# Projection units, LayerNorm statistics and column sums put at other places of a transformer layer

**Profiler page.** One profiled execution on the slowest core, in us unless ns is written; L12 is line 12 of the kernel. 1 busy time (PEld: TensorE's weight loads), 2 busy tenths in 40 slices (PEclk: granted clock), 3 DMA queues, 4 the chain that ended last, 5 costly groups with the idle time before them and its releaser, 6 DMA issues.

```text
span 5716.4 us, 60077 instructions; the slowest of 8 cores (5638.3 to 5716.4 us)
## 1 busy us (share of the span) xinstructions
PE 4727.8 (83%) x21072; PEld 1986.3 (35%) x21072; DVE 1894.9 (33%) x2777; ACT 1065.9 (19%) x1266; POOL 1998.5 (35%) x3784
## 2 busy tenths in 40 slices
PE   4678898844768868853999989999899998999998
PEld 2233333311222222221444434444344443444433
DVE  4655541254544433422333212332123322133200
ACT  1200000122436657731111100111001110011000
POOL 1011111001221111122565545664456555466443
PEclk8789999856878879986999999999999999999987
DMA  4233334113443444344555556655566557565454
GB/s 92 73 63 57 58 58 59 44 38 77 100 102 86 91 97 89 91 79 128 148 148 147 151 149 167 152 150 146 148 163 160 148 133 186 130 156 148 121 144 116
DMA packets 768745, 656.39 MB, mean 115 GB/s; under 512 B 266416, under 2 KB 731456, under 8 KB 764224
## 3 DMA queue, kind: packets, MB, share of 16 engines
q0 software_dynamic: 522592, 503.77, 38.2%
q1 hardware_dynamic: 245856, 148.78, 10.0%
HBM read 446.53 MB, written 58.98 MB: 88 GB/s over the span
## 4 chain that ended last, share of the span: by engine, by line
PE 47%; DMA 3%; DVE 2%; issue 1%; SPq 0%; ACT 0%; POOL 0%; DVEq 0%; ACTq 0%; POOLq 0%
PE pu L798 15%; PE pg L798 15%; PE pu L887 8%; PE pg L887 7%; DMA x1b<-x_scr 3%; PE psh L846 1%; DVE outst L913 1%; PE psh L754 0%; POOL wgub L97 0%; PE ptp L739 0%; SPq L97 0%; DVE outst L909 0%; DVE stats L198 0%; ACT xn2tok L210 0%; DVE xn2f L744 0%
## 5 line engine op out<-in xcount | busy, mean ns | idle before, releaser
L798 PE MATMUL pg<-xn2f,wgub 128*128 128x512 bf16 x4096 | 908.9, 383 | 31.4 <-DVE outst L913 15.8
L798 PE MATMUL pu<-xn2f,wgub 128*128 128x512 bf16 x4096 | 895.6, 379 | 0.3 <-DMA wgub<-wu_t 0.2
L292 PE MATMUL pq<-wbuf,xnf 128*128 128x512 bf16 x3072 | 743.5, 398 | 79.8 <-DVE xnf L278 43.1
L97 POOL DMA_DIRECT2D wgub<-wd_t x1024 | 540.8, 609 | 625.8 <-PE pu L887 471.1
L97 POOL DMA_DIRECT2D wgub<-wg_t x1024 | 540.8, 601 | 445.3 <-PE pg L798 397.5
L97 POOL DMA_DIRECT2D wgub<-wu_t x1024 | 540.9, 603 | 338.3 <-PE pu L798 300.1
L798 PEld LDWEIGHTS pg<-xn2f,wgub 128*128 128x128 bf16 x4096 | 403.3, 99 | 527.4 <-issue 56.0
L798 PEld LDWEIGHTS pu<-xn2f,wgub 128*128 128x128 bf16 x4096 | 400.5, 98 | 485.2 <-issue 6.1
L518 PE MATMUL oA<-ebAB,vbuf 128*65 128x512 bf16 (+3 forms) x640 | 250.5, 391 | 340.7 <-DVE oc L544 179.1
L505 ACT ACTIVATE ebAB<-sAB,consts 128x1024 bf16<-128x1024 f32 x384 | 446.9, 1202 | 445.5 <-PE sAB L489 439.2
L887 PE MATMUL pg<-wgub,h_sb 128*128 128x512 bf16 x2048 | 491.4, 401 | 33.5 <-DVE outst L913 32.7
(11 more groups left out here) (91 smaller groups left out, 3536.7 us busy)
## 6 DMA issues: line engine op xcount, KB each, us to landing
wgub<-wg_t POOLq DMA_DIRECT2D x1024, 128.0 KB, 2.4
wgub<-wu_t POOLq DMA_DIRECT2D x1024, 128.0 KB, 2.5
wgub<-wd_t POOLq DMA_DIRECT2D x1024, 128.0 KB, 2.5
wobuf<-wout POOLq DMA_DIRECT2D x256, 128.0 KB, 7.7
wbuf<-wqkv POOLq DMA_DIRECT2D x192, 128.0 KB, 8.4
xbuf<-x SPq DMA_DIRECT2D x16, 1024.0 KB, 5.3
xresb<-x POOLq DMA_DIRECT2D x64, 256.0 KB, 3.4
x_scr<-o1st POOLq DMA_DIRECT2D x64, 256.0 KB, 2.7
```

Source lines behind the costliest of these rows:

```text
L97: return emit(e, lambda eng, o=out_ap, i=in_ap: eng.dma_start(o, i), ctr)
L292: emit("tensor", lambda e, d=dcc, t=tt, w=wslot, p=par: e.matmul(pq[p][:, :], xnf[:, d, t * P:(t + 1) * P], wbuf[:, w, d, :], start=(d == ...
L798: mmv = emit("tensor", lambda e, d=dcc, i=icl, s=slot, ps=ps: e.matmul(ps[:, :], wgub[:, s, d, i * P:(i + 1) * P], xn2f[:, d, :], start=(d ...
```

**Old kernel.**

- time, median of 2 runs: 5699.15 us (5693.41 to 5704.9)
- profiled execution: its time, and the span of the slowest core: 5718.0 us, 5716.4 us
- spans of the eight cores: 5638.3 to 5716.4 us
- busy: TensorE, VectorE, ScalarE, GpSimd: 83%, 33%, 19%, 35%
- TensorE, gate and up products (L798): 1804.4 us busy, 8192 matmuls
- TensorE, down projection (L887): 969.0 us busy, 4096 matmuls
- TensorE, output projection (L625): 281.1 us busy, 160.3 us idle before it
- TensorE waits for `attnout<-stg` over the whole span: 119.8 us, 4 waits
- stretch 2640 to 2712 us: TensorE busy: 15.6 us of 72, granted clock 0.54

**Computes.**

```python
# per core: x is one [2048, 2048] sequence, float32; LN = layernorm without gain
h   = LN(x)
qkv = h @ Wqkv + b_qkv                  # 32 heads of 64, rotary on 32 dims of q, k
s   = (q @ k.T) / 8                     # causal mask: -10000 above the diagonal
x1  = x + softmax(s) @ v @ Wout + b_out
h2  = LN(x1)
g   = h2 @ ((gate_w - 128) * gate_scale[:, None]).T    # 8192 wide, 8-bit weights
u   = h2 @ ((up_w   - 128) * up_scale[:, None]).T
out = x1 + (silu(g) * u) @ ((down_w - 128) * down_scale[:, None]).T
```

**Change tried.** The three LayerNorm buffers and `ln2_stats` move ahead of stage A, so that they exist in stage B and in stage C. The statistics of the first two token tiles are emitted at the end of stage B, and the loads wait for the stores of query group 0. The first pair of projection units goes into head pair 2, the second into head pair 3, and one unit into each after that. In stage C the first four tiles' statistics and transposes are interleaved in another order; for later blocks the transposes of tile 2 move from column group 2 to 1, and `emit_hs` from behind column group 2's evictions to ahead of column group 3's.

```diff
--- before.py
+++ after.py
@@ -158,6 +158,9 @@
     C_NEG4 = consts[:, 4:5]
     C_NEG128 = consts[:, 5:6]
     stats = stack.enter_context(nc.sbuf_tensor("stats", [P, 32], F32))
+    x1buf = stack.enter_context(nc.sbuf_tensor("x1buf", [P, 2, DM], F32))
+    sq2 = stack.enter_context(nc.sbuf_tensor("sq2", [P, DM], F32))
+    xn2tok = stack.enter_context(nc.sbuf_tensor("xn2tok", [P, 2, DM], BF16))
 
     emit("vector", lambda e: e.memset(ones_sb[:, :], 1.0), ev)
     for col, val in ((0, 1.0 / DM), (1, 1e-5), (2, -1.0), (3, 0.125),
@@ -210,6 +213,26 @@
         xn_done = emit("scalar", lambda e: e.activation(
             xn_out, xb, AF.Identity, bias=NMI, scale=ISTD), es)
         return xn_done
+
+    x1_rel = [None, None]
+    ln_state = {}
+    xn2tok_rel = [None, None]
+
+    def ln2_stats(tg, ts, st_wait=None):
+        par = ts % 2
+        tt = tg * 4 + ts
+        rwait("sync", x1_rel[par])
+        if st_wait is not None:
+            wait("sync", stx1[0], st_wait[0])
+            wait("sync", stx1[1], st_wait[1])
+        lv = dma("sync", x1buf[:, par, :], x1_scr[tt * P:(tt + 1) * P, :],
+                 ldx1[par])
+        wait("vector", ldx1[par], lv)
+        wait("scalar", ldx1[par], lv)
+        rwait("scalar", xn2tok_rel[par])
+        ln_state[(tg, ts)] = emit_ln(
+            x1buf[:, par, :], sq2[:, :], par, xn2tok[:, par, :])
+        x1_rel[par] = (es, ln_state[(tg, ts)])
 
     with contextlib.ExitStack() as sa:
         xnf = sa.enter_context(nc.sbuf_tensor("xnf", [P, DC, T], BF16))
@@ -427,6 +450,7 @@
         xres_rel = [None, None]
         o1st_rel = [None, None]
         units_done = {-2: 0, -1: 0}
+        ux1_done = {}
         wout_units = []
         wo_ld = [0, 0]
 
@@ -529,7 +553,8 @@
                     av_q.append(av_emit)
                     if len(av_q) >= 2:
                         av_q.pop(0)()
-                    if wout_units and kt == 2:
+                    if wout_units and fc >= 2 and (
+                            kt == 2 or (kt == 3 and fc in (2, 3))):
                         wout_units.pop(0)()
                 while av_q:
                     av_q.pop(0)()
@@ -657,12 +682,15 @@
                 if u == 15:
                     wo_rel[1] = (mm, mm.n)
                     units_done[qg] = mm.n
+                    ux1_done[qg] = (stx1[0].n, stx1[1].n)
 
             wout_units = [
                 (lambda u=u, f=wout_unit: f(u=u)) for u in range(16)]
             if qg == NQG - 1:
                 while wout_units:
                     wout_units.pop(0)()
+        ln2_stats(0, 0, st_wait=ux1_done[0])
+        ln2_stats(0, 1, st_wait=ux1_done[0])
         B_CTRS = [mm, ev, es] + stx1 + sth2
         flush()
 
@@ -671,9 +699,6 @@
         return nc
     with contextlib.ExitStack() as sc:
         xn2f = sc.enter_context(nc.sbuf_tensor("xn2f", [P, DC, 512], BF16))
-        x1buf = sc.enter_context(nc.sbuf_tensor("x1buf", [P, 2, DM], F32))
-        sq2 = sc.enter_context(nc.sbuf_tensor("sq2", [P, DM], F32))
-        xn2tok = sc.enter_context(nc.sbuf_tensor("xn2tok", [P, 2, DM], BF16))
         wgub = sc.enter_context(nc.sbuf_tensor("wgub", [P, 2, DC, 512], BF16))
         wdb = wgub
         h_sb = sc.enter_context(nc.sbuf_tensor("h_sb", [P, 64, 512], BF16))
@@ -693,7 +718,6 @@
 
         barrier(B_CTRS)
 
-        x1_rel = [None, None]
         psT_rel2 = [None, None]
         gu_rel = [None, None]
         gu_ld = [0, 0]
@@ -710,21 +734,6 @@
 
         guf_prev = [0]
         lnhs = {}
-        ln_state = {}
-        xn2tok_rel = [None, None]
-
-        def ln2_stats(tg, ts):
-            par = ts % 2
-            tt = tg * 4 + ts
-            rwait("sync", x1_rel[par])
-            lv = dma("sync", x1buf[:, par, :], x1_scr[tt * P:(tt + 1) * P, :],
-                     ldx1[par])
-            wait("vector", ldx1[par], lv)
-            wait("scalar", ldx1[par], lv)
-            rwait("scalar", xn2tok_rel[par])
-            ln_state[(tg, ts)] = emit_ln(
-                x1buf[:, par, :], sq2[:, :], par, xn2tok[:, par, :])
-            x1_rel[par] = (es, ln_state[(tg, ts)])
 
         def ln2_tp(tg, ts):
             par = ts % 2
@@ -761,9 +770,12 @@
                 hsr[:, :], psh[:, :], AF.Identity, scale=C_NEG128), es)
             lnhs[tg] = (xn2_ev, hs_es)
 
-        for ts in range(4):
-            ln2_stats(0, ts)
-            ln2_tp(0, ts)
+        ln2_tp(0, 0)
+        ln2_stats(0, 2)
+        ln2_tp(0, 1)
+        ln2_stats(0, 3)
+        ln2_tp(0, 2)
+        ln2_tp(0, 3)
         emit_hs(0)
         gu_prefetched = [False]
         for tg in range(NQG):
@@ -893,6 +905,8 @@
                     if hg == 3 and q4 == 3 and tg + 1 < NQG:
                         gu_ld[0] = load_gu(0, 0, 0, wd_rel[0])
                         gu_prefetched[0] = True
+                if hg == 3 and tg + 1 < NQG:
+                    emit_hs(tg + 1)
                 dn_mm = mm.n
                 for ts in range(4):
                     pd = (pg + pu)[ts]
@@ -926,10 +940,9 @@
                     elif hg == 1:
                         ln2_tp(tg + 1, 1)
                         ln2_stats(tg + 1, 3)
+                        ln2_tp(tg + 1, 2)
                     elif hg == 2:
-                        ln2_tp(tg + 1, 2)
                         ln2_tp(tg + 1, 3)
-                        emit_hs(tg + 1)
             h_pe_done = mm.n
             gu_rel = [(mm, h_pe_done), (mm, h_pe_done)]
```

**Forecast.** The prediction took TensorE to bound the kernel, with the change acting where it stands idle. Its terms, 38 - 5 + 13 + 3 = 49 us, gave 5650 us, range 5615 to 5685.

**Outcome.** Faster: a run takes 0.89% less time than it did.

The changed kernel takes 0.9911 of the time of the kernel before, 95% interval 0.9887 to 0.9935, which is 51 us less on 5699.15 us. The plain median of its 15 executions, 5730.18 us, also holds executions in which one die ran at a lower clock; the undisturbed ones lie between 5634.1 and 5660.37 us.

What follows compares the result with a forecast made beforehand.

Steps and rivals of the forecast that it cites:

- The wait was predicted to stay and only to be filled: Query groups 1 to 3: chain not shortened; TensorE held before head pair 1 until about the same moment, 1386.30, as before.
- the 38 us: Query groups 1 to 3: rest of head pair 0 (6, 10, 14 key tiles) done during the wait; 36 us, taken as 38.
- The 5 us taken back for lost filler: Head pairs 0 and 1 lack projection filler; in group 1, where TensorE often waits for VectorE's copies, 5 us are lost.
- The stage turn: Between attention and FFN: first two tiles' statistics leave the waiting stretch and TensorE round trips overlap; 13 us of roughly 25.
- The down projection: FFN down projection: column sums moved to group 3 save about 1 us per block, 3 us in all.
- the wait for the transposes would move and not vanish: Down projection: the 17.88 us wait before the transposes moves to the end of column group 1, behind the same evictions.
- the delay of the last evictions by the column sums: Down projection: the counter of the column sums moved to group 3 also delays the last evictions; no size given.
- The strongest counter-case: Doubled units in head pairs 2 and 3 block VectorE's and GpSimd's queues, old wait returns before head pair 1: 5710 us.
- the attention part: Query groups 1 to 3: 38 us gained by doing the rest of head pair 0 meanwhile, less 5 us for missing filler.

**Why the prediction was right.**

**The main cause.** The time fell because the first output-projection unit of each query group no longer stands in TensorE's in-order queue while `attnout` is not ready. Before, TensorE stood still for 90.1 us in three such waits. With this one part of the change alone the kernel took 0.9922 of the time before (0.9889 to 0.9955), 44 of the 51 us that the whole change saves (25 to 63 us by that interval).

**The wait was predicted to stay and only to be filled: right.** The forecast was that TensorE would be held before head pair 1 until about the same moment, and would gain only the rest of head pair 0. In the trace of after the wait for `attnout` in this stretch is 0, and the one for VectorE's copies of `oA` grew from 95.3 to 171.4 us; in group 2 head pair 0 fell from 56.1 to 18.6 us and head pair 1 rose from 21.4 to 37.1 us. The moment itself was met too: counted from the start of each group, TensorE's hold ended at 40.3, 37.4 and 31.8 us before and at 42.4, 40.4 and 32.1 us after.

**Its size: 38 - 5 = 33 us forecast, 32.5 us measured** in the stretch from group 1 to the last projection matmul (1278.8 to 1246.3 us). The first four head pairs of groups 1, 2 and 3 became 4.4, 15.4 and 19.7 us shorter, together 39.5 us where 38 were forecast, and the other twelve of each 2.0, 3.4 and 1.7 us longer. Two errors nearly cancel in the 38 us. It counted 6, 10 and 14 key tiles left in head pair 0, but the unit stood behind the scores of the third tile, whose exponential had ended, in group 1 at 1360.33, 26 us before the unit ran: of exponentials, by which the tiles were priced, 5, 9 and 13 were left. And a tile costs more than its exponential of 1.20 us: head pair 0, now without a unit, took 18.6 us for 12 tiles in group 2 and 21.9 us for 16 in group 3, 1.55 and 1.37 us each. The 5 us taken back for lost filler were booked on group 1 alone, though they fell on all three. The exactness is partly luck: the same stretch, with its code untouched, measured 1292.9 us in the kernel with the LayerNorm part alone, and with the units moved alone it was 1244.5 and 1249.6 us, so the gain lies anywhere from 29 us (1278.8 less 1249.6) to 48 us (1292.9 less 1244.5).

**What holds the chain was not asked in the prediction.** For the greater part it is the burst of 32 weight loads that GpSimd issues ahead of the last head pair's normalization. Issuing them takes 16.9 us, and the small transfer behind them, the reciprocals on their way through DRAM (`rb_scr`), then took 14.9 us to the next step, where it takes 2.1 us with no loads ahead. With 16 loads at the turn issuing took 8.5 us and that step 7.2 us, head pair 1 of group 2 took 22.9 us in place of 35.8 us, and the stretch fell by another 18 to 23 us; the time of the slowest core did not show it (0.9922 of the time before with 32 loads and with 16). With the normalization put ahead of the burst the wait came back at head pair 2 with 44.6 us. The Trainium skill, page "DMA: Bandwidth & Descriptors", section "SWDGE vs HWDGE vs iDMA", states that only one queue is allocated for DMAs issued from GpSimd, and that a load which also casts, as these from float32 to bfloat16 do, has to be issued there. The 14.9, 7.2 and 2.1 us agree with one shared queue, but do not show it; whether `rb_scr`, which does not cast, would land sooner from another engine was not tried.

**The stage turn: 13 us forecast, 16.8 us measured; the move was read rightly, the size of this term was off by 4 us.** The prediction took half of roughly 25 us, VectorE's wait of 15.12 us for its first load and a round trip of TensorE of 10.30 us. In the two traces the way from the first load behind the barrier to the first gate matmul fell from 59.4 us (2649.25 to 2708.66) to 34.4 us (2643.27 to 2677.68), which is 25 us too, but of other pieces: 10.0 of the 15.12 us passed before the barrier and were not to be gained there, and a wait for a load stayed, as VectorE starts the third tile at 2649.99, 6.7 us behind the barrier. What left the stretch are the turns of two tiles, 12.2 us each, and 3.2 us between the last two, less 2.5 us by which the first tile behind the barrier and the steps behind the last tile came later. In return the barrier was passed 20.4 us after the start of VectorE's last projection add in place of 10.7 us, because the statistics of two tiles stand ahead of it. The price for that was set at 12 us and is 9.7 us. On these two cores that makes 15.3 us, in the medians 16.8 us. Of this the slowest core shows little when the part is alone: 0.9991 of the time before (0.9970 to 1.0011).

**The down projection: 3 us forecast, 3.2 us read, but within the scatter.** Its three stretches were 286.2, 285.8 and 285.5 us before and 284.0, 283.8 and 286.5 us after, while kernels that left this code alone showed medians from 284.4 to 288.7 us. No run moves this part alone, so the saving is not shown. That the wait for the transposes would move and not vanish was right: 17.88 us before column group 3, 21.13 us before column group 2 after. So was the delay of the last evictions by the column sums; TensorE's wait for the first of them stayed 1.94 us, since the sums occupy TensorE itself.

**The strongest counter-case, doubled units that block the queues of VectorE and GpSimd, did not occur.** That case was that two units in one head pair hold up these queues while the old wait returns before head pair 1. In group 2, head pairs 2 and 3 grew from 21.6 and 21.5 to 24.6 and 25.9 us, which is about one unit each (3.6 us of matmuls), and no wait for `attnout` came back.

The sum, 49 us and 5650 us, meets the measured 51 us. What the forecast got for the right reason is the attention part and the moved wait; that its three terms each come so near is partly luck, as the runs scatter by more than these differences.

**What to carry to other kernels.**

When an in-order engine stands at an item whose input is late, count the independent work behind it: moving the item back gains that work and no more, as long as the chain that feeds the input stays, and the wait reappears under another name at the next place where the two engines meet. One step of delay was as good as two here, as the next meeting point waits for the same chain. Then ask what the chain itself stands behind; here it was a burst of bulk loads ahead of the small transfer, and changing their order moved the wait, while splitting the burst made it smaller in the traces, by an amount that the time of the slowest core does not yet show.

**What was not expected.**

- An untouched stretch of 1279 us differed by 14 us between two profiled executions (1278.8 and 1292.9 us), more than most of the terms argued about here. A part of it is the landing of the small transfer: behind the same 32 loads it took 15.4, 13.4 and 11.7 us to the next step at the three turns in the longer one, and 11.5, 11.6 and 11.4 us in the other (medians of the cores). Against that, the turn of the stages repeated to about 1 us (78.0, 78.4, 78.1, 78.1, 78.3, 77.7 us).
- The gain was not the same on all cores: the attention stretch of the kernel after took 1231.7 to 1265.1 us on different cores, where before it took 1275.1 to 1285.0 us; with the LayerNorm part alone it was 1278 to 1308 us, so the spread is not a mark of the moved units alone. The traces do not settle why.
- The wait for a small transfer does not grow in proportion to the loads ahead of it: 2.1 us with none, 9.6 us right behind 16 and 11.5 us right behind 32 in the kernel before (group 1, medians of the cores), 14.4 us behind 32 with the units moved alone. What grows in proportion is GpSimd's issuing of the loads, 8.5 and 16.9 us.
